# Four conv layers with group norms: corner matmuls between the next tile's products, corner tiles interleaved with the first image, and setup and the change of group rearranged

**Profiler page.** How to read it: one execution, slowest core, us unless ns; L and a number is a source line. 1 busy time by engine, 2 the same in 40 slices (tenths; PEclk the granted TensorE clock), 3 DMA queues, 4 the chain that set the end, 5 groups by cost and what they waited for, 6 DMA issues and landing times. The chain is left out here.

```text
span 4178.2 us, 76672 instructions
## 1 busy us (share of the span) xinstructions
PE 3558.6 (85%) x24952; PEld 1103.2 (26%) x24952; DVE 3176.8 (76%) x3195; ACT 728.8 (17%) x788; POOL 2187.6 (52%) x1158
## 2 busy tenths in 40 slices
PE   3865799999999959996767649999999999599948
PEld 2222122222222214442223212222222222244413
DVE  5768688888888857776356868888888888477665
ACT  1366000000000021111323730000000000321114
POOL 3373677777778732220005627777878777322100
PEclk9887899999999979998879869999999999799969
DMA  5877999999999940000777969999999998310027
GB/s 151 212 286 273 285 314 310 315 311 315 315 316 311 315 165 24 25 22 0 206 198 208 339 231 311 323 307 313 315 311 318 314 314 271 124 29 23 0 47 233
DMA packets 293722, 940.07 MB, mean 225 GB/s; under 512 B 47240, under 2 KB 80080, under 8 KB 292176
## 3 DMA queue, kind: packets, MB, share of 16 engines
q1 hardware_dynamic: 292720, 937.67, 70.3%
q10 hardware_dynamic: 864, 0.54, 0.1%
HBM read 749.21 MB, written 153.41 MB: 216 GB/s over the span
## 5 line engine op out<-in xcount | busy, mean ns | idle before, releaser
L1558 DVE SCALAR_TENSOR_TENSOR arena<-ps,arena 128x1024 f32<-128x1024 f32 x1536 | 1791.2, 1218 | 282.8 <-PE ps L1165 220.0
L802 POOL TENSOR_TENSOR arena<-arena 128x1024 f32<-128x1024 f32 x768 | 1664.8, 2187 | 570.8 <-PE ps L1191 324.3
L1191 PE MATMUL ps<-arena,wq 128*32 128x512 f32 (+1 forms) x10752 | 1317.0, 600 | 0.0
L1165 PE MATMUL ps<-arena,sel 108*128 108x512 bf16 (+1 forms) x3072 | 839.8, 384 | 55.7 <-DMA arena<-product_splits 34.5
L1165 PEld LDWEIGHTS ps<-arena,sel 108*128 108x128 bf16 (+1 forms) x3072 | 205.4, 97 | 956.5 <-DVE arena L1558 569.4
L1234 PE MATMUL ps<-arena,conv1T 128*128 128x512 f32 x768 | 352.2, 621 | 121.6 <-POOL arena L469 100.3
L1191 PEld LDWEIGHTS ps<-arena,wq 128*32 128x32 f32 (+1 forms) x10752 | 272.4, 109 | 673.3 <-issue 619.6
L959 ACT ACTIVATE arena<-ps 128x512 f32<-128x512 f32 x128 | 76.5, 597 | 2069.7 <-PE ps L1191 2069.7
L1234 PE MATMUL ps<-arena,conv2T 128*128 x768 | 353.0, 620 | 29.2 <-DVE arena L1599 29.2
L464 POOL TENSOR_TENSOR arena<-arena 128x576 f32<-128x576 f32 x32 | 47.8, 1495 | 507.6 <-DVE arena L464 498.0
L1632 DVE TENSOR_TENSOR X<-ps,X 32x512 f32 x256 | 273.4, 1068 | 10.4 <-PE ps L1257 6.4
(11 more groups left out here) (179 smaller groups left out, 2458.4 us busy)
## 6 DMA issues: line engine op xcount, KB each, us to landing
arena<-offset_halves SPq DMA_DIRECT2D x768, 512.0 KB, 7.2
arena<-padded_images SPq DMA_DIRECT2D x1024, 164.8 KB, 5.5
padded_images<-arena SPq DMA_DIRECT2D x128, 528.0 KB, 5.4
arena<-padded_images SPq DMA_DIRECT2D x128, 494.2 KB, 6.3
arena<-in_x_dram SPq DMA_DIRECT2D x88, 384.0 KB, 8.9
arena<-arena SPq DMA_DIRECT2D x64, 438.4 KB, 7.8
offset_splits<-arena SPq DMA_DIRECT2D x32, 768.0 KB, 4.0
X<-in_x_dram SPq DMA_DIRECT2D x11, 2048.0 KB, 10.9
```

Source lines behind the costliest of these rows:

```text
L802: po.tensor_tensor(A[x % NA], cf[t % NCF], window(1 + kind, b, tap), ALU.mult)\
L1165: last = nc.tensor.matmul(banks(2 * (n % RING) + h), sel[0:k_rows, tap, b % GP, :], st[kind][e][0:k_rows, PX1 * h:PX1 * h + PX1], start=Tr ...
L1191: last = nc.tensor.matmul(rows(banks(6 + b % 2))[C * q:C * q + C], weights, source, start=of_unit < 2, stop=of_unit >= NITEMS // GB - 2)
L1558: stt(out=A[x % NA], in0=rows(banks(2 * (n % RING), 2)), scalar=0.0, in1=window(1 + kind, b, tap), op0=ALU.max, op1=ALU.mult).then_inc(dve ...
```

**Timings so far.**

| | us |
|---|---|
| time, median of 3 runs (4180.39 to 4184.05) | 4181.64 |
| the profiled execution's own time | 4180.09 |
| its span | 4178.2 |
| TensorE busy | 3558.6 (85%) |
| VectorE busy | 3176.8 (76%) |
| GpSimd busy | 2187.6 (52%) |
| ScalarE busy | 728.8 (17%) |
| mean granted clock of TensorE | 0.922 of full speed |

**Task.**

```python
x = x + _L0_conv_ref(_gn(x), ...)   # depthwise 3x3 whose taps come from the mean of each image and channel
x = x + _L1_conv_ref(_gn(x), ...)   # 3x3 deformable convolution, offsets by a convolution, clipped to +-1
x = x + _L2_conv_ref(_gn(x), ...)   # the third layer:
    #   ll, ch, cv, cd = haar_dwt(x), each transposed        -> 128 channels of 64 x 64
    #   t = conv3x3(pointwise(depthwise3x3(t)))
    #   t = gelu(t), haar_idwt of its four subbands (corners a, b, c, d of each 2x2 block)
x = x + _L3_conv_ref(_gn(x), ...)   # 3x3 convolution of signs, PReLU, and a 1x1 skip convolution
def _gn(v): return (v - mean) / sqrt(var + 1e-5)    # per image and channel
```

**Patch.** In the third layer the corner matmuls of tile n stand between the second and third of the four products of tile n+1, and VectorE adds one tile's corners after the outputs of the next tile. The corner staging tiles no longer share memory with the layer's other buffers. Only three of the eight corner tiles are made and stored ahead of the first image's first tile, the others between its tiles. Setup has two S buffers and two PSUM areas for the transposes, the stack of the first layer stands at the other end of the arena and is loaded from the time when the weights are turned, all of the first group's x is loaded at the start, and its statistics and means come within setup. x is loaded in eight parts, so that one eighth is left for the change of group, and the last group no longer loads and measures another group's x. The loops over groups are unrolled on all engines.

```diff
 
-        XPARTS = 4
+        XPARTS = 8
...
-        STATS_AFTER = (6, 7, 10, 11, 13, 14)
+        STATS_AFTER = (4, 6, 8, 10, 12, 14, 15)
...
+
+        CORNERS_FOR = [min(2 * n + 3, NS) for n in range(N2)]
+        CORNERS_BY = [min(2 * n + 5, NS) for n in range(N2)]
+
...
-            for k in range(XPARTS - 1):
+            for k in range(XPARTS):
                 load_rows(k, slice(0, 1))
...
-            with sy.Fori(0, NG) as g:
-
-                sy.wait_ge(o_ready, 2 + N0 * g)
-                load_rows(XPARTS - 1, ds(g, 1))
+            for g in range(NG):
+
+                if g:
+                    load_rows(XPARTS - 1, slice(g, g + 1))
 
                 for i in range(N0):
                     if i == 0:
-                        sy.wait_ge(setup_act, 4)
+                        sy.wait_ge(blocks_turned, NTURN)
                         hold(sy, x_loaded[0], 16 * (g + 1))
...
+                stored = 0
+                for n in range(N2):
+                    for i in range(stored, CORNERS_FOR[n]):
+                        store_corners(i)
+                    stored = CORNERS_FOR[n]
                     for u in range(2):
-                        i = 2 * j + u
-                        sy.wait_ge(cor_act, g * NS + i + 1)
-                        sy.wait_ge(cor_dve, g * NS + i + 1)
-                        n = RS // 2 * ROW2
-                        for k in range(4):
-                            sy.dma_start(cor_d[k][:, ds(i * n + ROW2, n)], cs[u][:, k].rearrange("p h w -> p (h w)"))\
-                              .then_inc(cor_stored[u], 16)
-                for u in range(2):
-                    hold(sy, cor_stored[u], COR0 * (1 + NS // 2 * (g + 1)))
-                for b in range(GB):
+                        hold(sy, cor_stored[u], COR0 * (1 + NS // 2 * g + (stored + 1 - u) // 2))
+                    load_corners(0, n // 2, n % 2)
+                for b in range(1, GB):
...
-                    if i % 2 and i // 2 < XPARTS - 1:
-                        load_rows(i // 2, ds(1 - g, 1))
-            for k in range(XPARTS - 1):
-                sy.wait_ge(x_loaded[k], 16 * (NG + 1))
+                    if g + 1 < NG and i < XPARTS - 1:
+                        load_rows(i, slice(g + 1, g + 2))
...
-                src = ps[:, 0:taps * P].rearrange("p (t c) -> p t c", c=P)
+                at = n % 2 * 4 * BANK
+                src = ps[:, at:at + taps * P].rearrange("p (t c) -> p t c", c=P)
...
+            def deviation(s):
+                ac.wait_ge(mv_ready, s + 1)
+                ac.activation(std[:, :], mv[:, 1:2], ACT.Sqrt, bias=v(V_EPS)).then_inc(std_ready, 1)
+
+            deviation(0)
...
-                with ac.Fori(0, NS // 2) as j:
-                    for u in range(2):
-                        i = 2 * j + u
...
+                def make_corners(i):
+                    u = i % 2
+                    ac.wait_ge(cor_stored[u], COR0 * (g * (NS // 2) + i // 2 + 1))
...
+                made = 0
+                for n in range(N2):
+                    for i in range(made, CORNERS_BY[n]):
+                        make_corners(i)
+                    made = CORNERS_BY[n]
+                    first_bank(0, g * GB, n, n % 2)
+                second_conv(g * GB)
...
-                if n:
-                    pe.wait_ge(blocks_copied, n)
+                if n > 1:
+                    pe.wait_ge(blocks_copied, n - 1)
                 taps = dst.shape[1]
                 for t in range(taps):
-                    last = nc.tensor.transpose(ps[:, t * P:(t + 1) * P], S[:, t, :], ident[:, :])
+                    at = n % 2 * 4 * BANK + t * P
+                    last = nc.tensor.transpose(ps[:, at:at + P], S[n % 2][:, t, :], ident[:, :])
                 last.then_inc(blocks_turned, 1)
...
+
+            def means(g):
+                pe.wait_ge(l0_step, L0_STEPS * g + 1)
+                nc.tensor.matmul(banks(7)[0:3 * C, 0:GB], rep3[:, :], mb[:, :], start=True, stop=True)\
+                  .then_inc(padm_ready, 1)
+                pe.wait_ge(avg_ready, g + 1)
+                for t in range(TAPS):
+                    last = nc.tensor.matmul(ps[:, 6 * BANK + t:6 * BANK + t + 1], w1T[:, t, :], avg[:, :],
+                                            start=True, stop=True)
+                last.then_inc(dyn_ready, 1)
+
+            means(0)
...
-                def products2(conv, bq, q, weights, source):
+                def products2(conv, bq, q, weights, source, between=None):
 
                     w = 2 * N2 * bq + conv * N2 + q
                     for k, used, credit in ((1, c1_ready, 1), (2, m2_used, 2), (0, odd_ready, 1), (3, even_ready, 1)):
+                        if k == 0 and between is not None:
+                            between()
                         pe.wait_ge(used, credit + w)
...
-                    with pe.Fori(0, N2 // 2) as j:
-                        for u in range(2):
-                            q = 2 * j + u
-                            pe.wait_ge(v2_ready, 2 + (N2 + 1) * bq + q + 2)
-                            products2(1, bq, q, conv2T, V2)
-                        for u in range(2):
-                            e = N2 * bq + 2 * j + u
-                            for par in range(2):
-                                pe.wait_ge(gel_ready, 4 + 2 * e + par + 1)
-                                pe.wait_ge(x2_done, 2 * e + par + 1)
-                                nc.tensor.matmul(banks(4 + 2 * u + par), idwt[:, :, :].rearrange("p a c -> p (a c)"),
-                                                 gel[u][par], start=True, stop=True).then_inc(idwt_ready, 1)
+
+                    def corners_of(n):
+                        e, u = N2 * bq + n, n % 2
+                        for par in range(2):
+                            pe.wait_ge(gel_ready, 4 + 2 * e + par + 1)
+                            pe.wait_ge(x2_done, 2 * e + par + 1)
+                            nc.tensor.matmul(banks(4 + 2 * u + par), idwt[:, :, :].rearrange("p a c -> p (a c)"),
+                                             gel[u][par], start=True, stop=True).then_inc(idwt_ready, 1)
+
+                    for n in range(N2):
+                        pe.wait_ge(v2_ready, 2 + (N2 + 1) * bq + n + 2)
+                        products2(1, bq, n, conv2T, V2, (lambda: corners_of(n - 1)) if n else None)
+                    corners_of(N2 - 1)
...
+            for n in range(XPARTS - 2):
+                ve.wait_ge(x_loaded[n], 16)
+                for c in range(4 * n, 4 * n + 4):
+                    image_stats(c)
...
-                if n:
-                    ve.wait_ge(blocks_turned, n)
+                if n > 1:
+                    ve.wait_ge(blocks_turned, n - 1)
                 taps = dst.shape[1]
                 for b in range(GB):
-                    last = nc.vector.tensor_copy(S[C * b:C * b + used, 0:taps, C * b:C * b + C],
+                    last = nc.vector.tensor_copy(S[n % 2][C * b:C * b + used, 0:taps, C * b:C * b + C],
                                                  view[C * b:C * b + used])
                 last.then_inc(blocks_filled, 1)
-                if n < 6:
-                    if n % 2 == 0:
-                        ve.wait_ge(x_loaded[n // 2], 16)
-                    for c in range(4 * n, 4 * n + 4):
+                if n in (2, 3):
+                    k = XPARTS - 4 + n
+                    ve.wait_ge(x_loaded[k], 16)
+                    for c in range(4 * k, 4 * k + 4):
...
+            def moments(g):
+                statistics(LAYERS * g)
+                nc.vector.tensor_scalar(avg[:, :], mv[:, 0:1], rstd[:, 0:1], nmr[:, 0:1], ALU.mult, ALU.add)\
+                  .then_inc(avg_ready, 1)
+                nc.vector.tensor_scalar(mb[:, :], blk[:, :], mv[:, 0:1], None, ALU.mult)
+                nc.vector.tensor_scalar(qs[:, :], v(V_NFS), rstd[:, 0:1], None, ALU.mult)
+                nc.vector.tensor_scalar(qb[:, :], nmr[:, :], v(V_NFS), 1.0, ALU.mult, ALU.add).then_inc(l0_step, 1)
+                ve.wait_ge(padm_ready, g + 1)
+                padm_ps = banks(7)[0:3 * C, 0:GB]
+                nc.vector.tensor_copy(padm[0:3 * C, :], padm_ps)
+                for k in range(2):
+                    last = nc.vector.tensor_scalar(pads[0:3 * C, k, :], padm_ps, ind[0:3 * C, k:k + 1], None, ALU.mult)
+                last.then_inc(l0_step, 1)
+
+            moments(0)
...
+                if g:
+                    hold(ve, x_loaded[XPARTS - 1], 16 * (g + 1))
+                    for c in range(4 * (XPARTS - 1), 4 * XPARTS):
+                        image_stats(c)
+                    moments(g)
 
...
+                def first_conv(bq, n, u):
+                    ve.wait_ge(gel_ready, 4 + 2 * N2 * bq)
+                    ve.wait_ge(v2_ready, (N2 + 1) * bq + n + 1)
+                    outputs2(0, bq, n, u)
+                    ve.wait_ge(even_ready, 1 + 2 * N2 * bq + n + 1)
```

(130 more changed lines are left out.)

77 lines of the change are left out of this document (28 added, 49 removed).

**Outcome.** Change in run time: -2.3%.

The changed kernel takes 4083.52 us (median of 4 runs, 4076.46 to 4091.6) against 4181.52 for the kernel before: ratio 0.9765, 95% interval 0.9746 to 0.9785, or 98 us less. The profiled execution took 4081.07 us and has a span of 4079.0.

What follows compares the result with a forecast made beforehand. The third layer was taken as bound by TensorE's products except where VectorE adds two tiles' corners at once; gains 39 + 4 + 14 + 6 + 5 = 68 us gave 4113 us, range 4088 to 4142.

Steps and rivals of the forecast that it cites:

- The stop in mid-image: Third layer, second convolution: 3.65 us wait and 2.9 us of slower matmuls go; net 4.9 us, eight times: 39 us.
- The stop between images: Third layer: this stop stays, since two tiles of adds still come together there; 1.7 us of corner matmuls move ahead.
- ScalarE's gelu as a new wait: Third layer, way to not faster: corner matmuls wait for gelu in 24 places, 3 us idle each; slower 0.03.
- The corner tiles: Before the third layer: first product near 1529 instead of 1548.2, third tile waits about 13 us; 2 us per group.
- the slow start: Third layer's first image: the third tile's products start slowly after waiting about 13 us, leaving 2 us gain per group.
- Setup 14: Before the first layer: pipelined transposes and statistics off the path bring its convolution forward by about 14 us.
- change of group 6: Between groups: last load and its eight statistics halve, 13.38 and 4.84 us become about 10 and 2.4; 6 us.
- end 5 us: End of the kernel: needless loads and statistics go, with waits such as the 3.21 us; 5 us.

**Why the prediction was right in direction and 30 us short.**

The kernel is 98 us faster, and the main cause is the one that was forecast: with corner matmuls set between the next tile's products and one tile added at a time, TensorE no longer stops in the middle of an image's second convolution. Before, VectorE added two tiles' results in one piece of 17.2 us there, and the next products waited 3.65 us for it. With only that part put back in pairs the changed kernel took 4124.35 us instead of 4083.52, 40.8 us more, with a spread of 4104.7 to 4139.22. The other parts, by the same kind of run: unrolled group loops 17.8 us (4182.2 to 4164.37 for the kernel before with that alone), x in eighths and nothing loaded for a third group 11.3 (4164.37 to 4153.09), corner tiles interleaved with the first image 7 by its stage and 13 by the medians, and the setup, read from the traces only, 12 (first layer's first matmul at 102.9 and 90.9 us), of which 3 come already with unrolled loops and x in eighths (100.0). That makes 86 to 92 of the 98 us; 6 to 12 are not put down to a part, and each part is known to some us only.

- **The stop in mid-image: right.** The forecast was a 3.65 us stop and 2.9 us of slower matmuls behind it, less 1.7 us of corner matmuls that no longer hide: 4.9 us for each of eight images, 39 in all. From one image's last product to the next one's it was 102.5 us and became 96.0, 96.0 and 97.5 in the first group, a little more than forecast because the clock behind the stop between images came back somewhat earlier in two of the three (66 matmuls in 30.3 and 30.1 us, and 31.6 in the third, where they had taken 31.3 to 31.5). Where the matmuls behind the old stop had not been slow, in the second group's first image (18 in 7.99 us), only 2.1 us were gained. Over the eight images the two traces give 42 us. The slow matmuls are the clock: the granted clock was 1.00 before the stop and 0.74 in the 18 matmuls behind it, after TensorE had been idle for 3.65 us. The Trainium skill, TensorE: Matmul & The Clock Gate, section "HAM oscillation — how this bites in real kernels", describes a kernel in which the matmuls behind each wait (there for a DMA) run at the lower clock, so that a gap is paid as idle time and again as slower matmuls. This case's trace agrees, with 3.65 and 2.9 us.
- **The stop between images: right.** It was forecast to stay, because two tiles' adds still come together there. It did: 3.79 us, behind 16 adds of 17.37 us.
- **ScalarE's gelu as a new wait: rightly held unlikely.** The forecast's way to a slower kernel was that the corner matmuls wait 3 us for gelu in 24 places. In the changed kernel they wait for it only at the end of an image, 0.40 us, or 0.2 to 0.3 twice.
- **The corner tiles: mechanism right, size too small.** The forecast had the first product 19 us earlier and 17 us of it given back by a stop of 13 us before the third tile and a slow start behind it, 2 us net in each group. Measured were 20.3 earlier (50.0 to 29.7) and 13.5 given back (the first convolution of the first image took 57.0 instead of 43.6 us), 7 us net. The term that was mis-sized most is the slow start: the forecast left some 4 us for it, and the stop of 12.24 us cost 1.2 (the same 96 matmuls took 44.9 us in two pieces and 43.7 in one). The stop itself was 0.8 shorter than forecast. With all eight tiles stored ahead, the other parts kept, the stage took 7.4 us more in both groups together, against 4 forecast; the rest of the 14 in the traces is not the interleaving's.
- **Unrolled group loops: the step that failed.** The forecast's sum has no term for them; it took each stretch whose lines were unchanged to keep its time, and gave no reason. The 32 statistics behind the third layer, in a hardware loop of their own inside the group loop, took 23.98 us in the first group; with the group loop of VectorE unrolled in the kernel before, and nothing else, they took 19.23, and 19.23 instead of 23.34 in the second group, and the kernel 13.2 us less. VectorE's sequencer needed 736 ns for a turn of this loop before, more than the 593 ns at which the statistics can follow one another, and 518 with the group loop unrolled. SyncE's loop adds 4.1 us between the last store's issue and the next load's, of which 3.7 are the jump back to the loop's start; unrolled alone it gave 3 us of a shorter wait, too little to show in the time. This missing term of 17.8 us (11 to 21 by its interval; the rows show 8.9 + 3 of it) is the largest part of the 30; the corner tiles add 3 to 9, and the rest is open.
- **Setup 14, change of group 6 and end 5 us: near, the second in part by luck.** Measured 12, and 7.9 and 5.8 in the traces. Of the 7.9, 3 are SyncE's loop, which the forecast did not have. The wait for the last part of x fell from 13.38 to 5.47 us and not to the forecast 10, but half the bytes account for only some 2.5 us of that (7.4 us from the load's issue to the first statistic, against 10.0 in the kernel with SyncE's loop unrolled); 3 are SyncE's loop, and for 2.5 VectorE now works, at four other statistics.

What stays open: why the sequencer's steps are shorter when no loop stands around the short one. The trace shows which they are (from the branch to the next instruction 191 ns instead of 288, and across the statistic 123 instead of 238), not what they spend the time on, and no run tells the engine from the compiled code. The first and second layers scatter between executions on the same lines (112 to 118 us, and 1276 to 1290), which is why parts of under 5 us are told here by their rows.

**What to carry to other kernels.**

Where TensorE feeds an engine that then adds the results, look at how much of that engine's work comes in one piece: 17 us in one piece stopped TensorE although the mean load of 11.3 us per tile was below TensorE's 12.1, and two pieces of 8.7 us didn't. Price such a stop as the idle time and, in most places, the slower matmuls behind it. Compare also the structure of the loops around the work, not only the work: where a stretch is a short loop of small instructions on the critical path, a loop around it that could be unrolled is a term of the sum.

**What was not expected of the hardware.**

- A 32-turn loop of 0.68 us statistics on VectorE takes 23.3 to 24.0 us inside an outer hardware loop and 19.2 without the outer one (both groups; two kernels with it and six without it). Its sequencer takes 716 to 736 ns a turn in the one and 518 in the other, and back to back the statistics start 593 ns apart.
- SyncE let 4.1 us pass between the last DMA issue of one turn of its group loop and the first that follows in the next; unrolled, 0.05 us. From its branch to the next instruction it was 3.72 us.
- VectorE's four operations that factor a tile take 0.68 us each in the changed kernel while GpSimd is idle (1522.90 to 1525.3 us), and 0.69, 0.68, 1.65 and 1.69 us where GpSimd factors beside it from 1558.19 us on; the same four take 0.69, 0.69, 1.65 and 1.69 us in the kernel before, where GpSimd factors beside them from 1562.70 us on.
- The clock behind equal stops differs: after a stop of 3.58 us in the second group of the kernel before, 18 matmuls took 7.99 us, and after stops of 3.54 to 3.73 us in the other seven images 10.6 to 10.8 us. With all group loops unrolled three of the eight images had 7.99 us, and with the pairs put back into the changed kernel none. The Trainium skill, TensorE: Matmul & The Clock Gate, section "What's actually happening", says that the number of slow matmuls varies from run to run of one kernel. These rows show it to vary between the images of one run.
